# A Mamba block with a mixture of experts: the gate of the scan moved to GpSimd, the beginning rearranged, expert numbers read in batches

### Which function is being tuned?

```python
# x: 32 sequences of 256 tokens, 128 wide
xz = layernorm(x) @ W_in.T
x_inner, z = split(xz, 2)                            # 256 wide each
x_conv = silu(depthwise_causal_conv(x_inner, w_conv, b_conv))
delta, B, C = split(x_conv @ W_x.T, [256, 272])      # 16 states
delta = softplus(delta @ W_dt.T + b_dt)
state = exp(delta * A) * state + B * x_conv          # step by step in time
y = sum(state * C, states) + x_conv * D
x = x + layernorm((y * silu(z)) @ W_out.T)           # y * silu(z): "the gate"
# then 32 experts, 4 for each token, and one shared expert
n = layernorm(x)
scores, picks = top_k(softmax(n @ router_w.T + router_bias), 4)   # normalised
h = silu(n @ gate_w[e].T) * (n @ up_w[e].T)
out = sum(score * (h @ down_w[e].T)) + shared_expert(n)
x = x + layernorm(out)
```

### What does the change do?

The gate is split: ScalarE copies Y into yg (`copy_sums`, after its decays of chunks 4 to 7 and before `silu_x`), and GpSimd multiplies yg by sz in place (`gate`, after `times_c(u, 2)`). At the beginning x is loaded in four pieces, the identity first among the constants and the selector's source as three small pieces instead of one large one; the moments of x are computed in four steps, and the combination of W_x and W_dt moves behind the first projection. TensorE reads the packed expert numbers in four batches of 22 instead of one number in each group. A load of the staging buffer and the first loads of the groups come earlier, the picks of the first eight units are added three groups later, and the last norms are taken in batches of 5, 5, 5 and 1 units instead of four of 4. The diff is cut to its core.

```diff
@@ -289,13 +289,15 @@
-            NWD = 19
+            NWD = 18
+            XA, XB = 9 * TPU, TILES
...
                 sp.dma_start(X2[:, 0:TPU, :], unit_rows(x, 0)).then_inc(s_x0, 16)
+                sp.dma_start(idf[:], ident).then_inc(s_id, 16)
                 loads = [
@@ -307,14 +309,15 @@
                     (wr[:], routerT), (rbias[:], router_bias.partition_broadcast(P)),
-                    (idf[:], ident),
                 ] + [(wbc[:, h, r, :], W_xT[h * P:(h + 1) * P, DI:DI + 2 * NS]) for h in range(NH) for r in range(3)]
...
                     sp.dma_start(dst, src).then_inc(s_w, 16)
-                sp.dma_start(self32, sel).then_inc(s_sel, 16)
-                sp.dma_start(X2[:, TPU:TILES, :],
-                             x[UT:TOK, :].rearrange("(j p) d -> p j d", p=P)).then_inc(s_xr, 16)
+                sp.dma_start(X2[:, TPU:2 * TPU, :], unit_rows(x, 1)).then_inc(s_x1, 16)
+                for r in range(3):
+                    sp.dma_start(eye3[r * 2 * NS:(r + 1) * 2 * NS, :], ident[0:2 * NS, 0:2 * NS]).then_inc(s_sel, 16)
+                sp.dma_start(X2[:, 2 * TPU:XA, :], x[2 * UT:XA * P, :].rearrange("(j p) d -> p j d", p=P)).then_inc(s_xa, 16)
+                sp.dma_start(X2[:, XA:XB, :], x[XA * P:XB * P, :].rearrange("(j p) d -> p j d", p=P)).then_inc(s_xb, 16)
                 sp.dma_start(from_on_sb[:], from_on).then_inc(s_fo, 16)
@@ -395,6 +398,7 @@
                 sp.wait_ge(s_stx, 16 * UNITS)
+                load_stage(sp, SCATTERED_IN_SCAN)
                 sp.wait_ge(s_stT, 16 * UNITS)
@@ -402,12 +406,12 @@
             def _(pe):
-                pe.wait_ge(s_w, 16 * NWD)
-                for kc in range(NH):
-                    for mm in range(NH):
-                        last = pe.matmul(RB[kc][:, 0:DI], wxd[:, mm, kc * P:(kc + 1) * P], wdt[:, mm, :],
-                                         start=mm == 0, stop=mm == NH - 1)
-                    last.then_inc(s_wdm, 1)
+                def combine_delta():
+                    for kc in range(NH):
+                        for mm in range(NH):
+                            last = pe.matmul(RB[kc][:, 0:DI], wxd[:, mm, kc * P:(kc + 1) * P], wdt[:, mm, :],
+                                             start=mm == 0, stop=mm == NH - 1)
+                        last.then_inc(s_wdm, 1)
@@ -498,7 +502,7 @@
                     else:
-                        pe.wait_ge(s_yg, u * NH - 1 + h)
+                        pe.wait_ge(s_ye, u * NH - 1 + h)
                     pe.matmul(Y[h][:], diagD[:, h, :], xc[:, u % 2, h, :], start=True, stop=False)
@@ -595,6 +599,8 @@
                     project_x(u + 1, 1, 1)
+                    if u == -1:
+                        combine_delta()
                     broadcast(u, 6)
@@ -631,7 +637,10 @@
-                for n in range(-2, UNITS):
+                pe.wait_ge(s_id, 16)
+                body(-2)
+                pe.wait_ge(s_w, 16 * NWD)
+                for n in range(-1, UNITS):
                     body(n)
@@ -688,7 +697,7 @@
                         return
-                    act.wait_ge(s_xnm, 1 if f == 0 else 2)
+                    act.wait_ge(s_xnm, min(f, 2) + 1)
                     if f > 0:
@@ -704,6 +713,14 @@
                     act.activation(raw[:].rearrange("p j d -> p (j d)"), PB[:], ACT.Copy).then_inc(s_raw, 1)
+
+                def copy_sums(b, h):
+                    if not has(b):
+                        return
+                    act.wait_ge(s_sum, b * NCH + NCH - 1 + h)
+                    if b > 0:
+                        act.wait_ge(s_po, b)
+                    act.activation(yg[:, h, :], Y[h][:], ACT.Copy).then_inc(s_ye, 1)
@@ -789,13 +806,28 @@
+                def x_rstd(i, first, end):
+                    act.wait_ge(s_xmv, i + 1)
+                    act.activation(xln[:, first:end], xmv[:, first:end, 1], ACT.Ln, bias=eps[:]).then_inc(s_xln, 1)
+                    act.wait_ge(s_xln, i + 1)
+                    act.activation(xrs[:, first:end], xln[:, first:end], ACT.Exp, scale=-0.5).then_inc(s_xrs, 1)
+
+                def combined_delta():
+                    for kc in range(NH):
+                        act.wait_ge(s_wdm, kc + 1)
+                        act.activation(wdelta[:, kc, :], RB[kc][:, 0:DI], ACT.Copy).then_inc(s_wdc, 1)
+
                 def body(u):
...
                     decays(u, 7)
+                    copy_sums(u - 1, 0)
+                    copy_sums(u - 1, 1)
                     silu_x(u + 1, 0)
                     silu_x(u + 1, 1)
+                    if u == -1:
+                        combined_delta()
                     silu_z(u + 1, 0)
@@ -825,21 +857,17 @@
                 act.wait_ge(s_eps, 1)
-                for i, tiles in enumerate((slice(0, TPU), slice(TPU, TILES))):
-                    act.wait_ge(s_xmv, i + 1)
-                    act.activation(xln[:, tiles], xmv[:, tiles, 1], ACT.Ln, bias=eps[:]).then_inc(s_xln, 1)
-                    act.wait_ge(s_xln, i + 1)
-                    act.activation(xrs[:, tiles], xln[:, tiles], ACT.Exp, scale=-0.5).then_inc(s_xrs, 1)
-                    if i == 0:
-                        act.wait_ge(s_w, 16 * NWD)
-                        act.activation(Apos[:], Apos[:], ACT.Exp).then_inc(s_ap, 1)
-                        for kc in range(NH):
-                            act.wait_ge(s_wdm, kc + 1)
-                            act.activation(wdelta[:, kc, :], RB[kc][:, 0:DI], ACT.Copy).then_inc(s_wdc, 1)
-                        act.wait_ge(s_set, 2 + A_RING)
-                        body(-2)
+                act.wait_ge(s_set, 2 + A_RING)
+                x_rstd(0, 0, TPU)
+                body(-2)
+                act.wait_ge(s_w, 16 * NWD)
+                act.activation(Apos[:], Apos[:], ACT.Exp).then_inc(s_ap, 1)
+                x_rstd(1, TPU, 2 * TPU)
                 act.wait_ge(s_an, 1)
-                for n in range(-1, UNITS):
+                body(-1)
+                x_rstd(2, 2 * TPU, XA)
+                x_rstd(3, XA, XB)
+                for n in range(UNITS):
                     body(n)
@@ -890,6 +918,13 @@
+                def gate(b, h):
+                    if not has(b):
+                        return
+                    pool.wait_ge(s_ye, b * NH + h + 1)
+                    pool.wait_ge(s_sz[h], b + 1)
+                    pool.tensor_tensor(yg[:, h, :], sz[:, b % 2, h, :], yg[:, h, :], ALU.mult).then_inc(s_yg, 1)
+
                 def residual(b):
@@ -920,6 +955,8 @@
                     times_c(u, 2)
+                    gate(u - 1, 0)
+                    gate(u - 1, 1)
                     keep(u - 3)
@@ -940,9 +977,9 @@
                 pool.iota(gi[:], pattern=[[P, GT]], base=0, channel_multiplier=GT * P).then_inc(s_iota, 1)
-                pool.wait_ge(s_sel, 16)
-                pool.tensor_copy(selb[:], self32.rearrange("p (s m) -> p s m", s=2 * NS)).then_inc(s_sel, 1)
-                pool.wait_ge(s_sel, 17)
+                pool.wait_ge(s_sel, 48)
+                pool.tensor_copy(selb[:], eye3.unsqueeze(2).to_broadcast([3 * 2 * NS, 2 * NS, P])).then_inc(s_sel, 1)
+                pool.wait_ge(s_sel, 49)
                 for n in range(-2, UNITS):
@@ -1140,9 +1177,9 @@
                     chunk(u, 3)
-                    gate(u - 1, 0)
-                    gate(u - 1, 1)
                     x2_moments(u - 2)
+                    if u == 0:
+                        x_mean(2 * TPU, XB, 4)
                     for k in range(4, ROUTE_CHUNK - 1):
@@ -1176,17 +1213,18 @@
                 x_moments(0, TPU, 1)
+                x_mean(0, TPU, 1)
                 dve.wait_ge(s_w, 16 * NWD)
...
                     dve.tensor_tensor(wcomb[:, k, :], winx, wcv[:, k * DI:(k + 1) * DI], ALU.mult).then_inc(s_wc, 1)
+                dve.wait_ge(s_id, 16)
                 for h in range(NH):
...
                 dve.tensor_scalar(Aneg[:], Apos[:], -1.0, None, ALU.mult).then_inc(s_an, 1)
-                x_mean(0, TPU, 1)
-                dve.wait_ge(s_xr, 16)
-                x_moments(TPU, TILES, 2)
-                x_mean(TPU, TILES, 2)
+                dve.wait_ge(s_x1, 16)
+                x_moments(TPU, 2 * TPU, 2)
+                x_mean(TPU, 2 * TPU, 2)
                 dve.wait_ge(s_iota, 2)
@@ -1194,14 +1232,19 @@
                     dve.memset(field[:, j:j + 1], float(1 << FIELD + FIELD_BITS * j))
+                set_keepgoing(PARTS[0][1] * TPU)
+                dve.wait_ge(s_xa, 16)
+                x_moments(2 * TPU, XA, 3)
+                body(-1)
+                dve.wait_ge(s_xb, 16)
+                x_moments(XA, XB, 4)
                 dve.wait_ge(s_fo, 16)
                 dve.tensor_copy(from_on16[:], from_on_sb[:]).then_inc(s_rc, 1)
-                set_keepgoing(PARTS[0][1] * TPU)
-                for n in range(-2, UNITS):
+                for n in range(UNITS):
                     body(n)
+                evict_logits(UNITS - 3)
+                pick(UNITS - 3)
```

(56 more changed lines are left out.)

### Where does the old version spend its time?

The page is one execution under the profiler, slowest core; times in us unless marked ns, Lnnn a source line. Parts: engine busy times, 40 slices in busy tenths (PEclk is TensorE's granted clock), DMA queues, the critical chain, the costliest instruction groups (busy, mean ns, idle before and its releaser), DMA issues. The chain is left out here.

```text
span 1679.7 us, 20019 instructions
## 1 busy us (share of the span) xinstructions
PE 1454.5 (87%) x5560; PEld 807.4 (48%) x5560; DVE 1318.1 (78%) x1925; ACT 867.0 (52%) x1574; POOL 1168.9 (70%) x764
## 2 busy tenths in 40 slices
PE   3589899989989979899899887745999999999996
PEld 1234344344444334444444423323788888876664
DVE  3599999999999999999999999952433455556665
ACT  1675586477567545675675644312344444433445
POOL 0276766676667647999999977975777776677760
PEclk8699999999999979999999978967999999999998
DMA  6133333324324313242232222265676667652331
GB/s 179 51 126 126 103 113 108 133 90 129 112 91 133 108 69 128 99 161 89 94 111 86 97 76 71 90 253 154 195 203 193 185 187 186 188 140 76 100 99 57
DMA packets 171802, 209.36 MB, mean 125 GB/s; under 512 B 17492, under 2 KB 136532, under 8 KB 163156
## 3 DMA queue, kind: packets, MB, share of 16 engines
q1 hardware_dynamic: 149556, 162.45, 31.2%
q0 software_dynamic: 16384, 33.59, 6.8%
q10 hardware_dynamic: 5760, 12.06, 2.1%
HBM read 130.96 MB, written 77.07 MB: 124 GB/s over the span
## 5 line engine op out<-in xcount | busy, mean ns | idle before, releaser
L889 POOL TENSOR_TENSOR ARENA<-ARENA 128x2048 f32<-128x2048 f32 x128 | 580.3, 4534 | 205.9 <-DVE ARENA L995 204.6
L995 DVE TENSOR_TENSOR_SCAN ARENA<-ARENA,RB 128x1024 f32<-128x1024 f32 x256 | 585.4, 2287 | 9.5 <-DVE RB L989 0.7
L510 PE MATMUL Y<-ARENA,idf 128*128 128x512 f32 x1024 | 509.7, 622 | 14.0 <-POOL ARENA L889 13.9
L779 ACT ACTIVATE ARENA<-dl,Aneg 128x510 f32<-128x510 f32 x512 | 337.3, 710 | 228.6 <-DVE ARENA L995 227.6
L989 DVE TENSOR_TENSOR RB<-xc,RB 128x1024 f32<-128x1024 f32 x256 | 309.4, 1208 | 7.2 <-PE RB L491 7.2
L1390 POOL DMA_INDIRECT rows<-ys_scratch,IDX x256 | 245.0, 957 | 93.9 <-issue 77.4
L135 POOL DMA_INDIRECT xs_scratch<-stage,IDX x256 | 250.3, 978 | 85.6 <-issue 69.7
L510 PEld LDWEIGHTS Y<-ARENA,idf 128*128 128x128 f32 x1024 | 198.8, 197 | 196.6 <-issue 152.0
L491 PE MATMUL RB<-bcs,selb 96*128 96x512 bf16 x512 | 159.3, 394 | 99.2 <-DVE ARENA L995 96.7
L1451 PE MATMUL PGU<-ARENA,xgT 128*128 x704 | 190.9, 395 | 10.7 <-issue 4.9
L1622 DVE TENSOR_TENSOR hg<-sg,PGU 128x512 f32<-128x512 f32 x88 | 60.5, 688 | 159.2 <-ACT sg L1519 158.2
(11 more groups left out here) (165 smaller groups left out, 1799.3 us busy)
## 6 DMA issues: line engine op xcount, KB each, us to landing
ARENA<-c_scratch SPq DMA_DIRECT2D x64, 1024.0 KB, 4.8
xs_scratch<-zrow SPq DMA_DIRECT2D x88, 256.0 KB, 6.8
xg<-xs_scratch SPq DMA_DIRECT2D x88, 256.0 KB, 3.5
ys_scratch<-yo SPq DMA_DIRECT2D x88, 256.0 KB
xn_scratch<-xn SPq DMA_DIRECT2D x16, 256.0 KB, 2.4
xn2T_scratch<-xn2T SPq DMA_DIRECT2D x16, 256.0 KB, 2.0
xs_scratch<-stage,IDX POOLq DMA_INDIRECT x256, 2.3
ARENA<-in_gate_upT ACTq DMA_DIRECT2D x1, 4096.0 KB, 15.6
```

Of the source, the lines that this page charges most:

```text
L510: t = pe.matmul(Y[h][:], idf[:], state[k % H_RING][:, i * UT:(i + 1) * UT], start=False, stop=p == NPAIR - 1 and i == NP2 - 1)
L779: t = act.activation(a[:, i, :, 1:SEQ], dl[:, u % 2, h, :, 1:SEQ], ACT.Exp, scale=Aneg[:, h, n:n + 1])
L889: pool.tensor_tensor(state_pair[p % (H_RING // NH)], state_pair[p % (H_RING // NH)], Cq[n % CQ_RING][:, at_c:at_c + CW].unsqueeze(1).to_br ...
L995: dve.tensor_tensor_scan(state[k % H_RING], decay[k % A_RING], RB[k % 2][:], 0.0, ALU.mult, ALU.add).then_inc(s_scan, 1)
```

### How long did it take before?

| what | value |
|---|---|
| median of 3 runs | 1678.6 us (1677.27 to 1679.13) |
| the profiled execution's own time | 1681.8 us |
| its span in the profile | 1679.7 us |
| VectorE busy, 300 to 500 us | 196.01 of 200 us |
| TensorE busy, 300 to 500 us | 183.93 of 200 us |
| GpSimd busy, 300 to 500 us | 136.16 of 200 us |
| ScalarE busy, 300 to 500 us | 127.31 of 200 us |
| TensorE busy, 1110 to 1300 us | 151.84 of 190 us |
| TensorE busy, 1440 to 1679 us | 224.13 of 239 us |

### What was expected?

The prediction took VectorE to set the pace in the scan and summed 1678.6 + 122 (hold-up) - 19 (gates) - 25 (beginning) - 10 (short waits) = 1747 us. It predicted 1745 us, range 1700 to 1775.

### What happened to the run time?

The edit cost 7.3% of the run time.

The changed kernel takes 1800.24 us (1799.32 to 1802.19, 4 runs) against 1678.22 us (4 runs) for the one before: a ratio of 1.0729, 95% interval 1.071 to 1.0747. It is 122 us slower; 1745 us were forecast.

What follows compares the result with a forecast made beforehand.

Steps and rivals of the forecast that it cites:

- The chain: In the scan: ScalarE's first Silu waits for GpSimd's late gates, then table load, Silu, projection of z and chunk 7's broadcast follow.
- the size of the hold-up: In the scan, VectorE waits 7.3 us for chunk 7 and about 1.4 us for chunk 8's decay: 122 us in 14 units.
- VectorE's 19 us for the gates: In the scan, taking the gates from VectorE saves 1.26 us in each of 15 units, 19 us.
- The beginning: Before the scan: no wait for the moments of all of x, combination of weights moved behind the projection; 25 us gained.
- the 10 us expected from batched register loads, earlier loads and smaller last norms: Short waits touched by batched register loads, earlier loads and a smaller last batch of norms: 10 us gained, a guess.
- The strongest way to the other side: In the scan, the hold-up costs VectorE little: 1653 us at 2 us a unit; chance of faster by over 0.2%: 0.09.

### Why was the prediction right in direction and too small?

**The cause.** The scan is worked off in 16 units of 512 tokens, each in 16 chunks. Moving the gate from VectorE to GpSimd made the kernel slower by lengthening the scan from 1018 to 1158 us. With only the gate put back on VectorE the scan took 1017.8 us and the kernel 1658.6 us, where the changed kernel takes 1800.2 and the one before 1678.2. Most of the cost is the time at which the gate releases ScalarE's Silu of x for the next unit, and not the work that it adds: with the same gates on GpSimd, one product earlier in its order, the kernel took 1676.5 us, and with the gates left in place but the Silu of x released by the copies alone it took 1690.8 us, in one run. Of the 142 us between the gate on GpSimd and the gate on VectorE, 124 went with the earlier place and 18 stayed. In the trace of that kernel waits of the same kinds are left, 2.6 us for the broadcast of chunk 7 in a unit with scatters; whether any of the 18 us is the added work itself was not tried.

**The chain was read rightly.** The prediction said that the Silu waits for gates that stand behind a product of 4.5 us on GpSimd, that the projection of z and so the broadcast of chunk 7 wait for the Silu, and that the decay of chunk 8 comes late too. The trace shows this in all 14 units that prepare a next one, with the gate at 1.26 us on GpSimd for 0.67 us on VectorE. The Trainium skill, "Trainium Architecture — The Big Picture", "The five engines, in one table", calls GpSimd 2 times slower than VectorE at streaming elementwise work; the trace agrees, 1.9 times.

**The step that failed first is the size of the hold-up**, put at 7.3 us for the broadcast and 1.4 us for the decay, 122 us in 14 units. Measured are 131.2 and 23.3 us in total, 154.5 us or 11.0 a unit. Four things make up the difference of 33 us:
- The projection of z was put at about 1 us. It took 2.07 us and the broadcast behind it 1.06 instead of 0.59 us, since TensorE, idle for 7.7 us, had a granted clock of 0.50. In a unit without scatters the broadcast's wait was so 8.65 us; over the 14 units this is about 19 us.
- In the last five of these units GpSimd, which issues scatters between its products there, comes late to the product ahead of the gates; the wait is 9.79 us, 5.7 us in all.
- In six units chunk 8's broadcast was late as well, by 0.2 to 1.1 us, 4.6 us in all.
- The decay of chunk 8 came 1.67 us late instead of 1.4 us, 3.7 us in all.

For the load of a new function table ahead of that Silu the prediction took 1.28 us, and the Silu began 1.30 us after the load did. The Trainium skill, "ScalarE: Activation LUTs", "What ACT_TABLE_LOAD costs", adds a drain of 1.38 us for 2.66 us in all; no such gap shows here between load and Silu, so the measured 1.28 us stands.

**One wait was left out of the sum.** VectorE also waits for ScalarE's copy of the projected output, 7.0 us in all before and 18.1 us after. The prediction put nothing for it. It is the late release again: ScalarE needs 21.6 us from the second Silu of z to the end of that copy in both kernels, and that Silu started 0.34 us after VectorE's product of chunk 7 before the change and 3.15 us after it now. In all three kernels with the gates on GpSimd the wait is 18.0 to 18.1 us, with the gate back on VectorE 8.6 us. VectorE's 19 us for the gates were saved as forecast. With all this, (131.2 + 23.3) + (18.1 - 7.0) - 19 - 5.8 us of smaller waits that went away (for GpSimd's sum, 4.6 to 0.9 us, and for the sums that the gate took, 2.1 us) make 140.8 us; the scan grew by 140.1. The prediction had 122 - 19 = 103.

**The beginning** was put at 25 us and gave 29.8: the first product of a chunk moved from 68.6 to 38.8 us.

**The second step that failed is the 10 us expected from batched register loads, earlier loads and smaller last norms**, called a guess there. The stretch behind the scan grew by 10.4 us. The shorter distance between groups, 3.5 us, gained 11.0 us over the 88 groups net of gaps of 2.94 us at the third batch of expert numbers and 9.95 us at the fourth; the start lost 11.8 us, with 13.05 us in which the first tokens had landed and TensorE ran nothing; two batches of numbers are read there. The last stretch lost 9.6 us since the first picks are added at group 45 instead of 42, behind that fourth batch: GpSimd's gathers waited 18.5 us for them. With this number alone set back, in the kernel with the gate on VectorE, the wait fell from 17.9 to 6.9 us and the time from 1658.6 to 1649.7 us. The last stretch then took 184.9 us, against 185.1 before the change, so the new batches of norms gained nothing that shows. That the gaps are the register loads was read from their place in the program and not tried alone.

Measured against the sum of 1747 us, 37 us of the miss lie in the scan and 20 behind it; the beginning took 5 back.

**The strongest way to the other side** was that the hold-up would be small, with a break-even at 3.9 us a unit. In the changed kernel it was 11.0.

### What carries over to other kernels?

Before moving an operation off the busiest engine, list who waits for its result, and put it on the new engine at the place where the old one gave that result, since every engine works in order and one late wait holds all that stands behind it. If a wait only guards a buffer, let it name the last use of that buffer: here one semaphore exchanged took the kernel from 1800.2 to 1690.8 us, in one run. Weigh the place against leaving the operation where it is: the earlier place on GpSimd gave 1676.5 us, the gate on VectorE 1658.6 us. The earlier place and the exchanged semaphore together were not tried. When a gap opens on TensorE, cost what follows it at the lower clock, and add the places that a second job of the new engine, such as scatters, pushes back.

### What did the runs show of the hardware that was not expected?

In the changed kernel TensorE was busy for 13.87 of the 15 us up to 545 us, at a granted clock of 1.00, and idle from 545.3 to 553.05 us. The clock was still 1.00 from 545.3 to 549 us, 0.79 on average from 549 to 551 us and 0.50 from 551 us on; it was 0.50 until 556.5 us, while TensorE worked again, and 1.00 from 557.5 us on. In the variant with the gates one product earlier the idle time before the projection in the unit at 950 us was only 2.04 us, after 6 us of work without a gap. The clock was still 1.00 from 956 to 958 us, fell to 0.50 just after the projection began (0.71 on average from 958 to 959 us, 0.50 from 959 to 961 us) and was 1.00 again by 962 us. The projection took 1.83 us and the broadcast behind it 1.06 us; in the unit at 540 us of the same kernel, with no such gap, they took 1.02 and 0.60 us.
